# Splitting the first images, patches and features in two, doubling the patch weights on chip, and constants on TensorE between the first stages

### What is the reference?

```python
# x: [32, 3, 128, 128], all float32; W: [768, 256]
def tok(x, W):              # patches of 16x16, 64 tokens of 768 features per image
    patches = patches_of(x).reshape(32, 64, 768)
    return einsum('bnf,fh->bnh', patches, W)
def attn(X, W_qkv, W_out):  # 16 heads of 64
    qkv = (X @ W_qkv).reshape(b, s, 16, 64, 3)
    q, k, v = qkv[..., 0], qkv[..., 1], qkv[..., 2]
    weights = softmax(einsum('bqhd,bkhd->bhqk', q, k) / 8)
    return einsum('bhqk,bkhd->bqhd', weights, v).reshape(b, s, 1024) @ W_out
def ffn(x, ...):            # 16 heads of 16, then one of 8 experts per token
    x = x + small_attention(layernorm(x))
    hn2 = layernorm(x)
    e = argmax(hn2 @ gate_w + gate_b)
    return x + (relu(hn2 @ w1[e] + b1[e]) @ w2[e] + b2[e])
h = tok(x, W)
h = h + attn(layernorm(h), W_qkv, W_out)
h = h + ffn(layernorm(h), ...)
```

### Which lines change?

- The first group's images are loaded in two pieces, 64 bands and 32 bands, each with a semaphore of its own. VectorE reorders each piece as it lands, ScalarE's queue stores each, and the first half of the features (images 0 and 1, whose bands lie in the first piece) is loaded as soon as the first piece is stored.
- The patch weights are read from HBM once, into partitions 0 to 63, and a transfer within SBUF copies them to partitions 64 to 127 after they have landed. Before, both halves were read from HBM.
- The first fold is shared: ScalarE folds pieces 0 to 5, VectorE pieces 6 to 11. ScalarE does one small Copy ahead of it all.
- TensorE multiplies constants (128x128 by 128x128, into a bank not in use) 20 times after the first patches are reordered, 16 times after the first piece is stored (before, 16 times after the whole store and 4 times after the features), 32 times between the first patch matmuls and the transposes of z, and 10 times behind those transposes.

```diff
@@ -40,6 +40,7 @@
 GT = GROUP * TOKENS
 FOLD = FEATURES // TOKENS
 BANDS = GROUP * CHANNELS * GRID
+EARLY_BANDS = 64
 TILES = IMAGES * TOKENS // P
 HEADS, D1, D2 = 16, 64, 16
 PAIRS = HEADS // 2
...
@@ -348,18 +355,22 @@
         expert_w1 = expert_w[:, :, 0:KH * FFN].rearrange("p e (k f) -> p e k f", k=KH)
         expert_w2 = expert_w[:, :, KH * FFN:].rearrange("p e (c h) -> p e c h", c=KF)
 
+        bands_of = patches.rearrange("n (i j) e -> (n i) j e", i=GRID)
+
         by_fold = features[:].rearrange("p (n a) -> p a n", a=FOLD)
 
         def store_patches(queue, g):
 
             queue.wait_ge(patch_rows_ready, g + 1)
-            queue.dma_start(patches.rearrange("n (i j) e -> (n i) j e", i=GRID),
-                            patch_rows[:].rearrange("p j r w -> p j (r w)")).then_inc(patches_stored, 16)
+            queue.dma_start(bands_of, patch_rows[:].rearrange("p j r w -> p j (r w)")).then_inc(patches_stored, 16)
 
         def load_features(queue, g):
 
-            queue.wait_ge(patches_stored, 16 * (g + 1))
             for half in range(2):
+                if isinstance(g, int) and g == 0 and half == 0:
+                    queue.wait_ge(early_stored, 16)
+                else:
+                    queue.wait_ge(patches_stored, 16 * (g + 1))
                 mine = patches[half * GROUP // 2 * CHANNELS:(half + 1) * GROUP // 2 * CHANNELS]
                 queue.dma_start(features[half * TOKENS:(half + 1) * TOKENS].rearrange("p (n e) -> p n e", e=PATCH * PATCH),
                                 mine.rearrange("n p e -> p n e")).then_inc(features_landed, 16)
...
@@ -389,10 +400,12 @@
                 src = x[bass.ds(g * GROUP, GROUP)].rearrange("b c (i r) w -> (b c i) r w", i=GRID)
                 sync.dma_start(image_rows[:], src).then_inc(image_landed, 16)
 
-            load_images(0)
-            for half in range(2):
-                sync.dma_start(tok_w_sb[half * TOKENS:(half + 1) * TOKENS], tok_w.rearrange("(a p) h -> p a h", p=TOKENS))\
-                    .then_inc(tok_w_landed, 16)
+            first_images = x[0:GROUP].rearrange("b c (i r) w -> (b c i) r w", i=GRID)
+            sync.dma_start(image_rows[0:EARLY_BANDS], first_images[0:EARLY_BANDS]).then_inc(early_landed, 16)
+            sync.dma_start(image_rows[EARLY_BANDS:], first_images[EARLY_BANDS:]).then_inc(image_landed, 16)
+            sync.dma_start(tok_w_sb[0:TOKENS], tok_w.rearrange("(a p) h -> p a h", p=TOKENS)).then_inc(tok_w_landed, 16)
+            sync.wait_ge(tok_w_landed, 16)
+            sync.dma_start(tok_w_sb[TOKENS:], tok_w_sb[0:TOKENS]).then_inc(tok_w_doubled, 16)
             for k in range(KH):
                 if k == 0:
                     sync.wait_ge(features_landed, 32)
...
@@ -786,10 +799,19 @@
                 if f is not None:
                     logits_out(part)
 
-            by_patch(0)
+            early = slice(0, EARLY_BANDS)
+            dve.wait_ge(early_landed, 16)
+            dve.tensor_copy(patch_rows[early], image_rows[early].rearrange("p r (j w) -> p j r w", j=GRID))\
+                .then_inc(early_rows_ready, 1)
+            late = slice(EARLY_BANDS, BANDS)
+            dve.wait_ge(image_landed, 16)
+            dve.tensor_copy(patch_rows[late], image_rows[late].rearrange("p r (j w) -> p j r w", j=GRID))\
+                .then_inc(patch_rows_ready, 1)
             dve.wait_ge(consts_made, 3)
             dve.tensor_reduce(side_mask[:], head_mask[:].rearrange("p (g s) -> p s g", s=2), AX_X, ALU.add)\
                 .then_inc(sides_ready, 1)
+            dve.wait_ge(features_landed, 32)
+            dve.tensor_copy(folds[:, FOLD // 2:], by_fold[:, FOLD // 2:]).then_inc(early_folds_ready, 1)
             dve.wait_ge(qkv_landed[0], 16)
             by_kind = qkv_raw[:].rearrange("p k (m c s) -> p k s m c", m=PAIRS, s=3)
             by_side = qkv_raw[:].rearrange("p k (m x c s) -> p k s m x c", m=PAIRS // 2, x=2, s=3)
...
@@ -969,7 +991,8 @@
                     for j in range(2):
                         proj.wait_read_in_previous(act, part, f"tok{j}")
                 act.wait_ge(features_landed, per_group(32, part.n, 32))
-                act.activation(folds[:], by_fold, ACT.Copy).then_inc(folds_ready, 1)
+                mine = slice(0, FOLD // 2 if part.kind == "start" else FOLD)
+                act.activation(folds[:, mine], by_fold[:, mine], ACT.Copy).then_inc(folds_ready, 1)
 
             def work(part):
                 c, f, n = part.c, part.f, part.n
...
@@ -1053,7 +1076,14 @@
                         from_ring(turn, part, f"zT{j}", zT[:, :, j * P:(j + 1) * P],
                                   lambda bank: bank[:, 0:HID].rearrange("p (k t) -> p k t", k=KH))
 
-            store_patches(act, 0)
+            act.wait_ge(consts_made, 1)
+            act.activation(act_started[:], eps[:], ACT.Copy)
+            act.wait_ge(early_rows_ready, 1)
+            act.dma_start(bands_of[0:EARLY_BANDS], patch_rows[0:EARLY_BANDS].rearrange("p j r w -> p j (r w)"))\
+                .then_inc(early_stored, 16)
+            act.wait_ge(patch_rows_ready, 1)
+            act.dma_start(bands_of[EARLY_BANDS:], patch_rows[EARLY_BANDS:].rearrange("p j r w -> p j (r w)"))\
+                .then_inc(patches_stored, 16)
             load_features(act, 0)
             fold(Part("start"))
             work(Part("start"))
...
@@ -1114,6 +1144,8 @@
                 pe.matmul(bank[0:32, 0:2], identity[:, 0:32], identity[:, 0:2], start=True, stop=True)
 
             def tokens(part):
+                if part.kind == "start":
+                    pe.wait_ge(early_folds_ready, 1)
                 pe.wait_ge(folds_ready, per_group(1, part.n, 1))
                 for j in range(2):
                     proj.wait_empty(pe, part, f"tok{j}")
...
@@ -1303,6 +1335,11 @@
                 pe.wait_ge(vectors_landed, 128)
                 pe.transpose(mix.banks[0][:, 0:ROWS], vector_rows[:], identity[0:ROWS, 0:ROWS]).then_inc(columns_turned, 1)
 
+            def keep_busy(count):
+
+                for _ in range(count):
+                    pe.matmul(score.banks[0][:, 0:P], identity[:], ones[:], start=True, stop=True)
+
             def work(part):
                 c, f, n = part.c, part.f, part.n
                 if c is not None:
...
@@ -1357,22 +1394,23 @@
                     turn_rows(part, "z2T", z2, norm["2"]["out"], f)
                 if c is not None:
                     out_proj(part, 1)
+                if part.kind == "start":
+                    keep_busy(32)
                 if n is not None:
                     turn_z(part)
+                if part.kind == "start":
+                    keep_busy(10)
                 if f is not None:
                     gate(part)
 
-            def keep_busy(count):
-
-                for _ in range(count):
-                    pe.matmul(score.banks[0][:, 0:P], identity[:], ones[:], start=True, stop=True)
-
             pe.wait_ge(consts_made, 3)
-            pe.wait_ge(patches_stored, 16)
+            pe.wait_ge(patch_rows_ready, 1)
+            keep_busy(20)
+            pe.wait_ge(early_stored, 16)
             keep_busy(16)
             pe.wait_ge(features_landed, 32)
-            keep_busy(4)
-            pe.wait_ge(tok_w_landed, 32)
+            pe.wait_ge(tok_w_landed, 16)
+            pe.wait_ge(tok_w_doubled, 16)
             work(Part("start"))
             pe.wait_ge(qk_sorted, 3)
             first = Part("first")
```

More of the change, by code:

```diff
@@ L177, in vit_tower @@
         eps = sb("eps", [P, 2])
+        act_started = sb("act_started", [P, 2])
         wait_carrier = sb("wait_carrier", [P, 1])
@@ L303, in vit_tower @@
         tok_w_landed = sem("tok_w_landed")
+        tok_w_doubled = sem("tok_w_doubled")
         qkv_landed = [sem(f"qkv_landed{k}") for k in range(KH)]
@@ L308, in vit_tower @@
         small_w_landed = sem("small_w_landed")
+        early_landed = sem("early_landed")
         image_landed = sem("image_landed")
@@ L311, in vit_tower @@
         fv_heads_zero = sem("fv_heads_zero")
+        early_rows_ready = sem("early_rows_ready")
+        early_stored = sem("early_stored")
         patch_rows_ready = sem("patch_rows_ready")
@@ L315, in vit_tower @@
         folds_ready = sem("folds_ready")
+        early_folds_ready = sem("early_folds_ready")
         slots_cleared = sem("slots_cleared")
```

### What did one profiled run look like?

One profiled execution on the slowest core, in us unless ns is written; L12 is line 12 of the kernel. 1 busy time (PEld: TensorE's weight loads), 2 busy tenths in 40 slices (PEclk: granted clock), 3 DMA queues, 4 the chain that ended last, 5 costly groups with the idle time before them and its releaser, 6 DMA issues.

```text
span 754.6 us, 16943 instructions
## 1 busy us (share of the span) xinstructions
PE 649.4 (86%) x6443; PEld 531.3 (70%) x6444; DVE 368.8 (49%) x892; ACT 245.9 (33%) x478; POOL 213.0 (28%) x344
## 2 busy tenths in 40 slices
PE   1698999999999999999999999954304999999995
PEld 1575776885885885886786886743204999999994
DVE  0325458368458458448547547635402434434341
ACT  0314145334335424425524534413011322323220
POOL 2242105105204203303213213302171233333332
PEclk9988999999999999999999999976656999999998
DMA  8772140140050050050042000099256111121210
GB/s 177 263 191 63 43 128 2 43 125 0 26 141 0 2 163 2 0 132 34 0 109 57 0 1 2 2 326 379 76 196 236 41 58 52 49 55 42 62 33 0
DMA packets 31194, 62.45 MB, mean 83 GB/s; under 512 B 2542, under 2 KB 19471, under 8 KB 29248
## 3 DMA queue, kind: packets, MB, share of 16 engines
q1 hardware_dynamic: 27184, 52.98, 23.6%
q0 software_dynamic: 3072, 7.54, 3.0%
q10 hardware_dynamic: 912, 1.57, 0.8%
HBM read 43.45 MB, written 19.55 MB: 83 GB/s over the span
## 4 chain that ended last, share of the span: by engine, by line
PE 76%; DVE 9%; issue 4%; DMA 3%; POOL 3%; ACT 3%; ACTq 0%; DVEq 0%; POOLq 0%; SPq 0%
PE proj L1109 25%; PE mix L1109 12%; PE score L1109 11%; PE proj L1173 6%; PE proj L1124 6%; PE turn L1222 4%; DVE max_f L648 3%; PE mix L1258 3%; PE mix L1240 2%; PE score L1191 2%; POOL slot_rows L579 2%; PE score L1208 2%; DVE fprobs L650 1%; PE turn L1135 1%; DVE sum_f L655 1%
## 5 line engine op out<-in xcount | busy, mean ns | idle before, releaser
L1109 PE MATMUL proj<-zT,qk_w 128*128 128x256 f32 x512 | 119.4, 388 | 1.4 <-ACT zT L939 1.4
L1109 PEld LDWEIGHTS proj<-zT,qk_w 128*128 128x128 f32 x512 | 96.8, 194 | 17.1 <-issue 2.0
L1109 PEld LDWEIGHTS score<-slot_inT,w_now 128*128 128x128 f32 x736 | 87.3, 195 | 5.4 <-issue 2.4
L1109 PE MATMUL score<-slot_inT,w_now 128*128 128x128 f32 x736 | 87.8, 278 | 3.7 <-issue 2.1
L1109 PE MATMUL mix<-expert_w,midT 128*128 x368 | 83.3, 379 | 0.8 <-DVE slot_out L908 0.8
L1109 PEld LDWEIGHTS mix<-expert_w,midT 128*128 128x128 f32 x368 | 68.1, 190 | 9.5 <-issue 1.1
L503 POOL TENSOR_TENSOR fprobs<-fprobs,rsum_f 128x512 f32<-128x512 f32 x32 | 32.7, 1044 | 142.0 <-DVE rsum_f L657 142.0
L1087 ACT ACTIVATE midT<-score,b_now 128x128 f32<-128x128 f32 x92 | 26.3, 369 | 122.1 <-PE score L1109 122.1
L1173 PE MATMUL proj<-v_w,zT 128*64 128x512 f32 x256 | 60.0, 601 | 2.9 <-DVE qkT L681 2.9
L1109 PE MATMUL proj<-out_w_sb,oT 128*128 128x256 f32 x256 | 59.6, 386 | 1.4 <-ACT h L939 0.6
L1109 PEld LDWEIGHTS proj<-out_w_sb,oT 128*128 128x128 f32 x256 | 47.7, 192 | 10.5 <-issue 4.0
(11 more groups left out here) (177 smaller groups left out, 1072.7 us busy)
## 6 DMA issues: line engine op xcount, KB each, us to landing
expert_w<-in_L_ffn_w SPq DMA_DIRECT2D x16, 1024.0 KB, 12.9
image_rows<-in_x SPq DMA_DIRECT2D x8, 768.0 KB, 5.2
slot_in<-slot_rows SPq DMA_DIRECT2D x23, 256.5 KB, 2.6
patches<-patch_rows SPq DMA_DIRECT2D x7, 768.0 KB, 4.3
features<-patches SPq DMA_DIRECT2D x14, 384.0 KB, 4.8
slot_rows<-empty_row SPq DMA_DIRECT2D x6, 769.5 KB, 7.5
qkv_raw<-in_L_attn_W_qkv SPq DMA_DIRECT2D x2, 1536.0 KB, 8.2
tok_w_sb<-in_L_tok_W SPq DMA_DIRECT2D x2, 768.0 KB, 11.4
```

Of the source, the lines that this page charges most:

```text
L1109: ins = pe.matmul(out_ap, lhsT, rhs, start=(n == 0), stop=(n == len(pairs) - 1))
```

### What were the times without the change?

| what | value |
|---|---|
| median of three runs | 756.93 us |
| profiled execution, its own time | 756.32 us |
| its span in the trace | 754.6 us |
| TensorE busy | 649.4 us (86%) |
| VectorE / ScalarE / GpSimd busy | 368.8 / 245.9 / 213.0 us |
| first images landed | 7.05 us |
| patch weights landed, two loads of 768 KB | 9.9 and 13.0 us after their issues at 1.3 and 2.1 us |
| first features landed | 22.65 us |
| transfer engines' busy share, 8 to 16.5 us / 16.5 to 22.6 us | 0.97 / 0.59 |
| first transposes of z on TensorE begin | 35.55 us |
| last part of the attention weights begins to be sorted | 33.81 us, on GpSimd, for 1.54 us |

### What did the forecast say?

The prediction took the serial run-in of the first 55 us, with everything behind it waiting for TensorE, to bound the kernel. Its terms, -4.0 -1.4 +3.8 -3.4 +0.6 = -4.4 us, led to 752.6 us, with a range of 749.3 to 757.5.

### Faster or slower?

The edit hardly moved the run time (-0.32%).

The changed kernel takes 753.5 us, the median of nine runs (751.54 to 756.29), against 756.36 us (754.99 to 759.19) for the kernel before, measured nine times beside it. The ratio is 0.9968, with a 95% interval of 0.9954 to 0.9982: 2.4 us faster, and clear of noise.

The account below looks back on a forecast made before the run.

Parts of the forecast that it names:

- features about 4 us earlier: In the serial run-in, split loads and stores land the first features at some 18.7 us rather than 22.67.
- the copy on chip moves the same bytes: Patch weights' copy within SBUF: as many bytes as the second read, but in long pieces; total bytes stay the same.
- the way that I named to end slower: Copy collides with feature load, features gain nothing, patch matmuls at half clock (5 us lost), constants overrun: about 761 us.
- the fold halves, 1.4 us: First fold, between feature load and patch matmuls: falls from 2.89 us to half, 1.4 us gained.
- constants lose 3.8 us and gain 3.4: The 32 and 10 constants around the transposes: 2.4 and 1.4 us of delay, against 3.4 gained in full-clock projections.
- 0.6 us for patch matmuls at a low clock: TensorE may idle some 4 us before the patch matmuls, which could then run slowly: 0.6 us lost.
- nothing later changes: Behind the first projections nothing changes, as the sorted weights are ready by then; no term in the sum.

### Why the prediction came out about right, and where its steps missed

I forecast 752.6 us, likely faster, in a range of 749.3 to 757.5. It measured 753.5 us, a ratio of 0.9968 (0.9954 to 0.9982). The direction held, and the time lies in the range; the gain was 2.4 us where the sum said 4.4. That the time came within 1 us of the forecast is partly luck: the kernel before ran at 756.36 us beside it, 0.6 us less than the 756.93 that the sum started from. The likeliest outcome that I named, faster by over 0.5% (0.54), did not come; the ratio lies within 0.5%, which I gave 0.38.

**The main cause.** The patch weights are read from HBM once instead of twice while the first patches are stored, and so the first features land at 19.25 us instead of 22.65. Before, the store was issued at 8.33 us on ScalarE's queue and took 8.22 us, beside two weight reads of 768 KB in 1 KB pieces on SyncE's; now its two pieces are stored from 7.28 to 12.38 us. With the second read put back, and all else of the change kept, the first piece's store took 7.95 us, the features landed at 20.89 us, and the kernel was no faster than before (ratio 1.0012, 0.9997 to 1.0028). With the single read kept and the images, reordering and store in one piece, the store took 4.43 us and the features landed at 19.30 us; the timed ratio of that kernel, 0.9989 (0.9971 to 1.0008), leaves open how much of this is left at the end.

What the store waited for shows in the profile of the two queues: q1 is SyncE's and q10 ScalarE's, with pieces moved, MB, and the time that they took as a share of 16 engines. From 8.5 to 12.5 us in the kernel before, and then from 12.5 to 16.5:

```profile
q1 hardware_dynamic: 786, 0.79, 113.9%
```

```profile
q10 hardware_dynamic: 112, 0.79, 51.9%
q1 hardware_dynamic: 183, 0.17, 25.0%
```

From 8.5 to 12.5 us with the single read and all else of the images in one piece:

```profile
q10 hardware_dynamic: 112, 0.79, 62.3%
q1 hardware_dynamic: 105, 0.46, 52.5%
```

The 0.79 MB of q10 are the whole store; what q1 moved are the reads of the weights and, with the single read, the start of the copy on chip. In the kernel before, nothing of it moved in the first 4.2 us after its issue; it moved in the next 4 us, when little of the reads was left. With one read all of it moved in the 4 us in which it had stood still before. So the store waited behind the second read, rather than being slowed by it. The Trainium skill ("DMA: Bandwidth & Descriptors", Queues, rings and completion order) says that each DMA engine takes turns between the queues that have work for it, packet by packet. These traces do not show such turns: from 8.5 to 12.5 us 0.79 MB of the reads moved ahead of all of the store. The measurement decides here: in this kernel a transfer on one queue waited for the reads that had been issued before it on the other.

**Step: features about 4 us earlier.** It was 3.4 us. The size was near, but two reasons that I gave for it failed. That the bytes stay the same is no reason for a gain; the gain is that the second half of the weights no longer stands ahead of the store. And I said that the split lets the first feature load overlap the second store. It does (the first load is issued at 11.62 us, the last store lands at 12.38), and nothing comes of it: the features are there only when the last half is, and that half waits for the whole store, which lands no earlier than in one piece (12.28 us). Reordering a piece of 32 bands takes as long as reordering all 96, 1.22 us, so the last store is issued later (8.53 against 7.85 us); and the first piece's store, issued at 7.28 us, moved nothing before 9.0 us, as the weights were still being read. The split was not without effect beside two reads, where the features came at 20.89 us instead of 22.65; beside one it brought nothing (19.25 against 19.30).

**Step: the copy on chip moves the same bytes.** Held, and it was paid for. It lands at 16.6 us, and the last half of the feature load takes 6.85 us against 5.40 before. I had read those 5.40 us as the load of all 768 KB; they are its last half, 384 KB. The first half was issued at 11.62 us, but from 12.5 to 14.5 us only the copy moved:

```profile
q1 hardware_dynamic: 32, 0.39, 95.4%
```

So the first condition of the way that I named to end slower, the copy in the way of the feature load, did come about; the features were early all the same, as the store had ended 4.2 us earlier.

**Step: the fold halves, 1.4 us.** Held: from the features to the first patch matmul 1.91 us against 3.24.

**Step: constants lose 3.8 us and gain 3.4.** The mechanism was right and both sizes were a little too kind to them. They cost 4.1 us (10.01 us from the last patch matmul to the first projection, against 5.92) and gave back 2.9 (projections 13.82 us at full clock against 16.72). The 32 took 7.34 us, not 6.6, and at full clock a record of the projections took 0.216 us, not the 0.208 that I took from 53 records in 11.00 us. A run without these 42 matmuls put the value matmuls at 50.58 us instead of 52.05 and took 0.9939 of the time before (0.9922 to 0.9957); those 42 alone, in the kernel before, made it slower (1.0024, 1.0003 to 1.0046).

**Step: 0.6 us for patch matmuls at a low clock.** This is the term that was mis-sized most. It was 1.6 us: 7.07 us against 5.43. The 36 constants ahead of the features now run from 8.64 to 18.28 us, which ends before the features land, and the 4 behind the features were taken away, so TensorE idled for 2.7 us before the patch matmuls, where it had idled for 1.7; the clock then fell to 0.50 within 1 us of their start. With those 4 put back it stayed at 1.00, the patch matmuls took 5.38 us, and the ratio was 0.9949 (0.9932 to 0.9966). In all eight kernels the clock stayed at 1.00 in the patch matmuls after idle stretches of up to 1.86 us and fell in them after those of 2.47 us and more. The Trainium skill ("TensorE: Matmul & The Clock Gate", What's actually happening) says that the slow clock is the default state and activity lifts it; the traces agree as far as the clock fell to 0.50 only behind the longer waits.

**Step: nothing later changes.** Held for the reason given: the sorted weights were ready at 32.83 us, well before the projections at 38.24. But the two traces do not stay 1.9 us apart. At the third group's fold the changed kernel is 1.2 us ahead, at the routing 0.5 us and at the end of the span 0.4 us. What took the rest is open; the profiled execution of the change was slower than its median, and a spread later on, told below, is as large as some of the terms above.

The sum of the measured terms, -3.4 -1.3 +1.6 +4.1 -2.9, is -1.9 us up to the value matmuls, and the timed runs say -2.4 (1.4 to 3.5 faster).

### What carries over to other kernels?

Matmuls that only keep the clock up belong in a gap and not past its end: they run in order, so each one left over when the data is ready is a delay (4.1 us here), and full clock gives back only half of the slow stretch (2.9 us here). They need not fill the gap to its last microsecond: 4 of them, which left 0.5 us idle, kept the patch matmuls at 5.38 us. Look for reads that were issued ahead of the one transfer on the chain; taking 768 KB of small pieces out of its way was worth more than cutting it in two, and a cut helps only if what waits can start on the first piece. When the front of a serial stretch moves earlier, follow the chain again: with only 18 and 2 constants in place of the 32 and 10 the overrun was gone, and the next limit showed at once, as the projections began at 34.18 us, right behind the last sort of the attention weights at 34.04.

### What did the runs show of the hardware that I had not expected?

A reordering copy on VectorE of 32 partitions took as long as one of 96 (1.22 us), so pieces cut by partitions cost it about double. These are rows of the timeline of the changed kernel; the whole, 96 partitions, took 1.22 us before.

```profile
5.81 1.44 DVE L804 COPY patch_rows<-image_rows 64x2048 f32<-64x2048 f32 x1 [5.66 <-DMA image_rows<-in_x]
7.28 1.22 DVE L808 COPY patch_rows<-image_rows 32x2048 f32<-32x2048 f32 x1
```

The piece of 64 partitions took more, 1.36 to 1.60 us. In all five kernels with the split it began between 5.64 and 5.89 us and ended between 7.24 and 7.26 us, however early it began; GpSimd was filling a tile beside it until 6.17 us. Whether that held it up was not tried.

A record of 128 columns took 0.115 us in the constants (7.34 us for 64), more than half of the 0.216 us of one of 256 columns in the projections at the same clock (13.82 us for 64). That is why 32 constants lasted 7.34 us and not 6.6. The weight loads beside them were as long: 7.22 us for 64 in the timeline.

In the first part with attention the clock falls a second time, after waits of TensorE from about 60 to 68 us, and stays down for either some 7 us or half of that, whichever kernel it is and with no cause that I could name. TensorE by windows, one row each of the kernel before, of the change, and of the change without the constants:

```profile
60.00:80.00 20.00, 16.28 (x265) 0.83 0.03 9
```

```profile
60.00:80.00 20.00, 16.28 (x267) 0.83 0.01 2
```

```profile
60.00:80.00 20.00, 15.71 (x232) 0.91 0.01 2
```

A mean of 0.83 over 20 us is 6.8 us at half clock, 0.91 is 3.6 us (the share that is missing, times two, times 20). The kernel before, the change, the one with both weight reads and the one with the constants alone had the long one, the other four the short one. Between the second and the third group's fold it was 58.8 to 59.6 us with the long one, 58.2 to 59.1 with the short one. Nor does the kernel alone decide: over the nine timed executions of the change the mean granted clock went from 0.942 to 0.951, and the time from 756.29 to 751.54 us. What picks the length was not tried; it is a reason to read a change of 2 us from the stage where it acts, and from medians, but not from two spans.
